# Adding beta to x inside the aggregation, and choosing two experts per token partly between the gate stage's copies

**Profiler page.** How to read it: one execution, slowest core, us unless ns; L and a number is a source line. 1 busy time by engine, 2 the same in 40 slices (tenths; PEclk the granted TensorE clock), 3 DMA queues, 4 the chain that set the end, 5 groups by cost and what they waited for, 6 DMA issues and landing times.

```text
span 1545.8 us, 31973 instructions
## 1 busy us (share of the span) xinstructions
PE 1172.7 (76%) x9909; PEld 778.4 (50%) x9909; DVE 1204.4 (78%) x2024; ACT 995.4 (64%) x2086; POOL 600.4 (39%) x561
## 2 busy tenths in 40 slices
PE   3048309999999999999999999303289999999300
PEld 2035205555555555555555557302278888888200
DVE  7999978777777767777776655889778888888497
ACT  5747866666666666666666667007668888888365
POOL 2000018444334433444443201701067777777310
PEclk9579759999999999999999999757599999999755
DMA  8012351110111111011111100637799999999797
GB/s 239 0 35 82 111 172 40 40 42 28 41 40 41 42 40 41 18 42 40 41 29 40 33 0 26 210 107 250 245 330 313 324 324 319 318 321 322 233 365 257
DMA packets 144024, 214.10 MB, mean 139 GB/s; under 512 B 29812, under 2 KB 110219, under 8 KB 143828
## 3 DMA queue, kind: packets, MB, share of 16 engines
q1 hardware_dynamic: 126666, 166.02, 32.4%
q0 software_dynamic: 15936, 45.91, 9.5%
q10 hardware_dynamic: 1330, 1.05, 0.4%
HBM read 114.07 MB, written 41.46 MB: 101 GB/s over the span
## 4 chain that ended last, share of the span: by engine, by line
PE 58%; DVE 23%; ACT 7%; DMA 6%; SPq 3%; issue 2%; POOL 0%; ACTq 0%; DVEq 0%; POOLq 0%
PE ps L1276 36%; PE ps L1266 9%; PE ps L1377 5%; PE ps L1389 5%; ACT arena L1162 4%; DVE keys L667 4%; DVE keys L666 4%; DMA arena<-xb_d 2%; ACT arena L1166 1%; DVE keys L820 1%; DVE arena L949 1%; PE ps L1313 1%; DVE arena L693 1%; DVE stats L642 1%; ACT arena L1151 1%
## 5 line engine op out<-in xcount | busy, mean ns | idle before, releaser
L1276 PE MATMUL ps<-arena 128*128 128x512 f16 x2548 | 654.4, 379 | 0.0
L1106 ACT ACTIVATE arena<-ps 128x512 f16<-128x512 f32 x637 | 379.8, 597 | 233.6 <-PE ps L1266 230.8
L743 DVE TENSOR_TENSOR arena<-kp,arena 128x1664 f16<-128x1664 f16 x196 | 225.2, 1149 | 121.0 <-PE ps L1266 65.4
L1276 PEld LDWEIGHTS ps<-arena 128*128 128x128 f16 x2548 | 222.7, 98 | 151.4 <-issue 0.8
L1266 PEld LDWEIGHTS ps<-arena 128*128 128x128 f16 x2548 | 195.8, 98 | 146.1 <-DVE arena L743 4.1
L1266 PE MATMUL ps<-arena 128*128 128x128 f16 x2548 | 246.5, 219 | 3.9 <-DVE arena L743 3.9
L743 DVE TENSOR_TENSOR arena<-listed,arena 128x1664 f16<-128x1664 f16 x196 | 231.5, 1181 | 0.0
L1162 ACT ACTIVATE arena<-ps,b1s,back 128x128 f32<-128x128 f32 x452 | 180.5, 449 | 64.6 <-DVE arena L949 43.0
L393 POOL DMA_INDIRECT xr<-yn_d,token x113 | 131.7, 1166 | 138.9 <-DVE target L920 71.5
L1377 PE MATMUL ps<-arena,keys 128*128 128x128 f16 x2616 | 165.1, 220 | 4.7 <-DMA keys<-arena 4.6
L1389 PE MATMUL ps<-arena 128*128 x904 | 165.7, 326 | 0.7 <-DVE arena L949 0.4
(11 more groups left out here) (267 smaller groups left out, 1590.6 us busy)
## 6 DMA issues: line engine op xcount, KB each, us to landing
keys<-arena SPq DMA_DIRECT2D x109, 512.0 KB
keys<-in_L_ffn_w_dram SPq DMA_DIRECT2D x44, 512.0 KB, 3.7
arena<-in_L_ffn_b_dram SPq DMA_DIRECT2D x113, 128.0 KB
arena<-y_d SPq DMA_DIRECT2D x101, 128.0 KB, 2.4
arena<-in_L_ffn_w_dram SPq DMA_DIRECT2D x16, 512.0 KB, 10.1
y_d<-arena SPq DMA_DIRECT2D x49, 128.0 KB, 1.8
yn_d<-arena SPq DMA_DIRECT2D x1, 6272.0 KB, 20.2
xb_d<-arena SPq DMA_DIRECT2D x1, 6272.0 KB, 19.9
```

The source lines that it names most:

```text
L743: last = V.tensor_tensor(hot[:, part, :].rearrange("p g (v w) -> p g v w", w=4), values.rearrange("p (g v w) -> p g v w", g=1, w=4).to_bro ...
L1106: A.activation(aT[:, g, :], ps[:, (u * NG + g) % 3, :], ACT.Copy).then_inc(s_at, 1)
L1276: last = T.matmul(ps[:, 3 + u, :], aT[:, g, j * 128:(j + 1) * 128], yk[:, g * 4 + j, :], start=g == j == 0, stop=g == NG - 1 and j == 3)
```

**Timings so far.**

| what | value |
|---|---|
| measured, median of 3 (lowest to highest) | 1543.11 us (1541.82 to 1544.47) |
| the profiled execution's own time / its span | 1547.51 us / 1545.8 us |
| busy over the span: PE, DVE, ACT, POOL | 76%, 78%, 64%, 39% |
| chain that ended last: PE, DVE, ACT, DMA | 58%, 23%, 7%, 6% |
| TensorE busy in 560 to 925 us (aggregation) | 365.00 of 365.00 us |
| TensorE busy in 925 to 980 us (end of aggregation, gate stage) | 53.04 of 55.00 us |
| TensorE busy in 980 to 1014 us (search) | 0.00 of 34.00 us, granted clock 0.55 |
| VectorE busy in 980 to 1014 us | 33.55 of 34.00 us |
| store of x + beta, 6272 KB, from issue to landing | 19.9 us |

**Computes.**

```python
def layernorm(x, eps=1e-5):            # no gamma, no beta
    return (x - x.mean(-1)) / sqrt(x.var(-1) + eps)

# x: 6250 x 256 fp32; src, dst: 200000 edges, sorted by dst
h = layernorm(x)
agg = segment_sum(h[src], dst, 6250)
x = x + ((agg + h) @ W1 + b1) @ W2 + b2             # W1 256x512, W2 512x256

xn = layernorm(x)
logits = xn @ gate_w + gate_b                       # 16 experts
vals, idx = top_k(logits, 2); p = softmax(vals)
expert(e, t) = relu(t @ w1[e] + b1[e]) @ w2[e] + b2[e]    # 256 -> 512 -> 256
y = xn + sum_k p[k] * expert(idx[k], xn)
out = x + (layernorm(y) * gamma + beta)
```

**Change tried.** GpSimd makes x + beta tile by tile inside the aggregation. At tile S it waits until VectorE has finished tile S - 2 and writes x + beta of that tile to a buffer of its own, not over x. SyncE stores each such tile (128 KB) as it comes, and the loop of 49 additions and the one large store behind the gate stage are gone. The search is cut in two: the first 32 tiles are searched in ten parts, one behind each of ten of the last thirteen copies of the gate stage, and the other 17 tiles after the last logits. The reload of the first group for the last stage is cut into fourteen transfers of one tile, spread over fourteen chunks.

```diff
+            def with_beta(r, S):                       # GpSimd
+                pool.wait_ge(s_x1, r * NT + S + 1 + TU)
+                pool.wait_ge(s_parked[S % TU], (r * turns(S % TU) + S // TU) * 16 + 16)
+                apart(pool)
+                P.tensor_tensor(xr[:, S % TU, :], x_sb[:, S, :], bet, ALU.add).then_inc(s_xb, 1)
+
             with pool.Fori(0, rounds) as r:
                 pool.wait_ge(s_next, r + 1)
                 for S in range(NT):
...
                     P.tensor_tensor(x_sb[:, S, :], x_sb[:, S, :], tmp[0], ALU.add).then_inc(s_self, 1)
+                    if S >= 2:
+                        with_beta(r, S - 2)
+                with_beta(r, NT - 2)
+                with_beta(r, NT - 1)
...
-            pool.wait_ge(s_gam, 32)
-            pool.wait_ge(s_yn, NT)
-            with pool.Fori(0, NT) as t:
-                nc.gpsimd.tensor_tensor(x_sb[:, DS(t, 1), :].rearrange("p a f -> p (a f)"),
-                                        x_sb[:, DS(t, 1), :].rearrange("p a f -> p (a f)"), bet[:, :], ALU.add
-                                        ).then_inc(s_xb, 1)
...
+            def park(r, S, u):                         # SyncE
+                sp.wait_ge(s_xb, r * NT + S + 1)
+                sp.dma_start(xb_d[DS(S * NP, NP), :], xr[:, u, :]).then_inc(s_parked[u], 16)
...
-            sp.wait_ge(s_xb, NT)
-            sp.dma_start(xb_d.rearrange("(t p) f -> p t f", p=NP), x_sb).then_inc(s_parked, 16)
...
-                if j == 3 * UR:
-                    reload(0)
+                if 0 <= j - 3 * UR < 2 * GR:
+                    k, t = divmod(j - 3 * UR, GR)
+                    sp.dma_start(own[0][k][:, t, :], (yn_d, xb_d)[k][t * NP:(t + 1) * NP, :]).then_inc(s_back[0], 16)
...
+            def highest(a, b, bank, k, part):          # VectorE
+
+                n, these = b - a, slice(a, b)
+                one = chosen[:, :, k * NT + a:k * NT + b].rearrange("p e t -> p t e")
+                values = masked[:, these, :] if k else logits[:, these, :]
+                if part == 0:
+                    if k == 0:
+                        link(V.tensor_tensor(values, ps[0:NP, bank, 0:n * X].rearrange("p (t e) -> p t e", e=X), over_tiles(gb[:, :], n), ALU.add))
+                    link(V.tensor_reduce(best[:, k, these], values, AX.X, ALU.max))
+                elif part == 1:
+                    link(V.tensor_tensor(one, values, over_experts(best[:, k, these], n), ALU.is_equal))
+                elif part == 2:
+                    link(V.scalar_tensor_tensor(one, one, -64.0, over_tiles(eix64[:, :], n), ALU.mult, ALU.add))
+                elif part == 3:
+                    link(V.tensor_reduce(which[:, k, these], one, AX.X, ALU.min))
+                else:
+                    link(V.tensor_tensor(one, over_tiles(eix[:, :], n), over_experts(which[:, k, these], n), ALU.is_equal))
+                    if k == 0:
+                        link(V.scalar_tensor_tensor(masked[:, these, :], one, -3.0e38, logits[:, these, :], ALU.mult, ALU.add))
+
             for t in range(NT):
                 evacuate(t, t % len(GB), t < len(GB))
+                if t == NT - 13:
+                    dve.wait_ge(s_lg, 32)
+                    dve.wait_ge(s_con2, 7)
+                    dve.wait_ge(s_gw, 32)
+                if NT - 13 <= t < NT - 3:
+                    highest(0, 32, 2, (t - NT + 13) // 5, (t - NT + 13) % 5)
 
             dve.wait_ge(s_lg, NT)
...
             for k in range(2):
...
+                for part in range(5):
+                    highest(32, NT, 3, k, part)
```

More of the change, by code:

```diff
@@ L231, in prog @@
         gam = carve(F, NP)
-        bet = carve(F, NP)
+        bet = listed[0:NP, 3456:3456 + F]
         GB = (0, 1, 4, 5, 6)
@@ L281, in prog @@
             sem(n) for n in ("s_ct", "s_xh", "s_xl", "s_l1", "s_hs", "s_hh", "s_hl", "s_ffn", "s_eo"))
-        s_eb = sem("s_eb")
         s_sum, s_bound, s_root, s_scales = (sem(n) for n in ("s_sum", "s_bound", "s_root", "s_scales"))
         s_stg = [sem(f"s_stg{u}") for u in range(8)]
-        s_whi, s_wlo, s_parked = sem("s_whi"), sem("s_wlo"), sem("s_parked")
+        s_whi, s_wlo = sem("s_whi"), sem("s_wlo")
+        s_parked = [sem(f"s_parked{u}") for u in range(TU)]
         s_back = [sem(f"s_back{u}") for u in range(4)]
@@ L291, in prog @@
         s_ob = [[sem(f"s_ob{h}{k}") for k in range(2)] for h in range(2)]
-        s_sqr, s_y, s_v3, s_std3, s_sh3, s_norm, s_fin, s_xb = (
-            sem(n) for n in ("s_sqr", "s_y", "s_v3", "s_std3", "s_sh3", "s_norm", "s_fin", "s_xb"))
+        s_sqr, s_y, s_v3, s_std3, s_norm, s_fin, s_xb = (
+            sem(n) for n in ("s_sqr", "s_y", "s_v3", "s_std3", "s_norm", "s_fin", "s_xb"))
         block = ctx.enter_context(nc.Block())
@@ L357, in _ @@
             pool.wait_ge(s_keys, 16)
+            pool.wait_ge(s_gam, 16)
+            for u in range(TU):
+                pool.sem_inc(s_parked[u], 16)
+            def with_beta(r, S):
[3 more added lines that the diff above has]
+                P.tensor_tensor(xr[:, S % TU, :], x_sb[:, S, :], bet, ALU.add).then_inc(s_xb, 1)
             with pool.Fori(0, rounds) as r:
@@ L444, in _ @@
             sp.dma_start(eb1q[:, :], eb1.rearrange("e (c n) -> (e c) n", c=128 // X)).then_inc(s_eb1, 16)
+            sp.dma_start(bet, beta.rearrange("(a n) -> a n", a=1).to_broadcast([NP, F])).then_inc(s_gam, 16)
             sp.wait_ge(s_z, 2)
@@ L465, in own_tile, with three_tiles @@
                 sp.dma_start(nat[:, u, :], y_d[DS(S * NP, NP), :]).then_inc(s_nat[u], 16)
-            def tiles_of(r):
[L468 to L474, removed]
+            def park(r, S, u):
+                sp.wait_ge(s_xb, r * NT + S + 1)
+                sp.dma_start(xb_d[DS(S * NP, NP), :], xr[:, u, :]).then_inc(s_parked[u], 16)
+            def three_tiles(r, e, parks):
+                for u in range(TU):
+                    own_tile(r, e * TU + u, u)
+                    if parks:
+                        park(r, (e - 1) * TU + u, u)
+                for a, w in enumerate((ew1, ew2)):
+                    sp.wait_ge(s_sq, (r * X + e) * 2 + a + 1)
+                    sp.dma_start(wld[a], w[DS(e, 1), :, :].rearrange("e (p c) n -> p (e c n)", p=128)
+                                 ).then_inc(s_wld[a], 16)
+            def tiles_of(r):
+                three_tiles(r, 0, False)
+                with sp.Fori(1, X) as e:
+                    three_tiles(r, e, True)
                 sp.wait_ge(s_self, r * NT + NT)
                 sp.dma_start(nat[:, 0, :], y_d[(NT - 1) * NP:NT * NP, :]).then_inc(s_nat[0], 16)
+                for u in range(TU):
+                    park(r, NT - 1 - TU + u, u)
+                park(r, NT - 1, 0)
             sp.wait_ge(s_first, 1)
@@ L498, in _ @@
             sp.dma_start(gam[:, :], gamma.rearrange("(a n) -> a n", a=1).to_broadcast([NP, F])).then_inc(s_gam, 16)
-            sp.dma_start(bet[:, :], beta.rearrange("(a n) -> a n", a=1).to_broadcast([NP, F])).then_inc(s_gam, 16)
             sp.dma_start(b1r, eb1.rearrange("e (a n) -> (e a) n", a=HA)).then_inc(s_b1r, 16)
+            for u in range(TU):
+                sp.wait_ge(s_parked[u], rounds * (16 * turns(u)) + 16)
             sp.wait_ge(s_yn, NT)
             sp.dma_start(yn_d.rearrange("(t p) f -> p t f", p=NP), yn).then_inc(s_ynd, 16)
-            sp.wait_ge(s_xb, NT)
-            sp.dma_start(xb_d.rearrange("(t p) f -> p t f", p=NP), x_sb).then_inc(s_parked, 16)
             sp.wait_ge(s_erow, 1)
@@ L528, in _ @@
             sp.wait_ge(s_wlo, X)
-            sp.wait_ge(s_parked, 16)
             for j in range(NCH):
@@ L799, in evacuate, with over_tiles, over_experts @@
                 V.tensor_copy(ynT[u], ps[:, GB[u], 0:FH * NP].rearrange("p (a n) -> p a n", a=FH)).then_inc(s_ynE, 1)
+            def over_tiles(a, n):
+                return a.rearrange("p (t e) -> p t e", t=1).to_broadcast([NP, n, X])
+            def over_experts(v, n):
+                return v.rearrange("p (t e) -> p t e", e=1).to_broadcast([NP, n, X])
+            def highest(a, b, bank, k, part):
[16 more added lines that the diff above has]
+                        link(V.scalar_tensor_tensor(masked[:, these, :], one, -3.0e38, logits[:, these, :], ALU.mult, ALU.add))
@@ L801, in _ @@
             for t in range(NT):
                 evacuate(t, t % len(GB), t < len(GB))
-            dve.wait_ge(s_lg, NT)
-            dve.wait_ge(s_con2, 7)
-            dve.wait_ge(s_gw, 32)
-            def over_tiles(a, n):
-                return a.rearrange("p (t e) -> p t e", t=1).to_broadcast([NP, n, X])
-            def over_experts(a):
-                return a.rearrange("p (t e) -> p t e", e=1).to_broadcast([NP, NT, X])
-            after(V.tensor_tensor(logits[:, 0:32, :], ps[0:NP, 2, :].rearrange("p (t e) -> p t e", e=X), over_tiles(gb[:, :], 32), ALU.add))
@@ L815, in _ @@
```

(30 more changed lines are left out.)

**Predicted.** Behind the gate stage VectorE alone was taken to set the time, in the aggregation TensorE. Terms of -15.3, -3 and +1 gave about -17 us, so 1526 us, range 1520 to 1534.

**Outcome.** The edit saved 1.0% of the run time.

| | before | changed |
|---|---|---|
| median of 4 executions (lowest to highest) | 1543.79 us (1541.82 to 1545.94) | 1529.77 us (1528.2 to 1533.3) |
| ratio, 95% interval | | 0.9897 (0.9879 to 0.9916) |
| span of the profiled execution | 1545.8 us | 1526.0 us |

The changed kernel is faster: 14.0 us by the medians, 15.9 us by the ratio, with an interval of 13 to 19 us.

The account below looks back on a forecast made before the run.

Parts of the forecast that it names:

- main term: Search behind the gate stage: without GpSimd's 49 additions VectorE's first comparison no longer waits, 15.3 us saved.
- the gain of the cut search: Gate stage and search: gate grows about 8 us, 7 us of search remain, against 17.8 us whole; 3 us saved.
- the 1 us allowed for the aggregation: Aggregation: VectorE's one-hots may be held up by GpSimd's extra addition per tile; 1 us lost.
- locked out by GpSimd: Search's first comparison: GpSimd's additions keep VectorE out at the memory both use, 16.86 us against 1.60.
- The 24 us feared: Aggregation: 49 additions push one-hots 0.5 us each beyond their slack, 24 us back, 1550 us; chance of slower 0.03.
- The sum: Whole kernel: -15.3 - 3 + 1, about -17 us.
- The small stores and the spread reload: Stores of single tiles and the last stage's reload in pieces: cost nothing visible.

**Why the prediction was right.**

It said 1526 us, with a range of 1520 to 1534; 1529.77 was measured. Its main term was read from rows of the kernel before and held. One reading was too general, the gain of the cut search was put 1 us too high, and the 1 us allowed for the aggregation came out at 0.8 by another way than the one named.

- **The main cause.** The kernel is faster because VectorE's first comparison of the search no longer waits for GpSimd's 49 additions of beta: it took 16.86 us before, where its twin in the second pass took 1.60. The prediction read it so and priced their removal at 15.3 us. That is shown: with the beta move alone the comparison took 1.60 us, and gate stage and search 15.3 us less; with the 49 additions put back on dead rows, and no large store behind them, it took 16.77 us and the kernel 16.1 us longer (1550.83 against 1534.69); with a store of 6272 KB in their place it took 1.60 us. GpSimd was busy 39% of the span and has 0% of the chain that ended last; its cost showed in one operation of another engine.
- **The step that was too general: "locked out by GpSimd".** It was taken to hold wherever the additions ran. With the search cut alone and the additions left where they were, the kernel took 1533.95 us against 1545.62, where I had expected 1553: the comparison, begun 6.5 us into the additions, took 1.40 us. The comparison was shut out only where the additions had run undisturbed for 10.8 us or more; why is not known. The forecast didn't suffer, since the additions were gone. But the two halves of the change don't add up: each alone recovers most of the same 15 us, in the traces 15.3 us for the beta move and 13.9 for the cut search (74.75 to 60.83), 17.3 together.
- **Two SBUF inputs.** The copies out of PSUM stayed at 0.42 us and the reduction at 0.97 beside the same additions; the comparison, with two inputs in SBUF, didn't. The Trainium skill, "SBUF — State Buffer", section "Who interferes with whom", says that such a VectorE instruction contends with a GpSimd instruction that reads SBUF, and that one with at most one SBUF input, outside the 2-port perf modes, does not. The trace agrees for these three. With the additions held back until 44 of 49 tiles had logits, though, an operation with one SBUF input was slowed too, a TENSOR_SCALAR of 16 elements from 0.18 to 0.65 us; which mode it ran in, the trace doesn't show. The same page of the Trainium skill, section "SBUF: two separate sides", says that whichever of the two engines starts first gets the pair of ports they share for the whole instruction. The comparisons that took 0.2 to 0.3 us longer fit that; where they took 16.6 to 21.9 us, some 22 to 30 additions went by first (one each 0.68 us), more than one instruction.
- **The cut search.** The prediction let the gate stage grow by 8 us and left 7 us of search behind it. In the traces the gate stage, from the statistics to the first operation behind the last logits, went from 41.65 to 49.76 us, 8.1 more, and the rest took 7.7 us; together 15.8 us stand against the 17.8 us of an unhindered whole search, a gain of 2.0 us where 3 were forecast. A part of 512 elements took 1.11 us, not 1.05.
- **The aggregation.** One more addition per tile was allowed 1 us, for one-hots held up. The statistics were ready 0.8 us later, but not for that reason. The one-hots were busy 38.9 us longer, out of VectorE's idle time; TensorE's wait for them stayed at 3 to 4 us, and its work on the tiles took as long as before (from 234.4 to 931.0 us, 234.3 to 930.9 before). Most of the 0.8 us is one operation of VectorE behind the last tile, which took 1.32 us instead of 0.73 and ended with a GpSimd iota that the last addition had pushed back. So the size of this term was right by luck. The 24 us feared from one-hots that come late for TensorE didn't come.
- **The sum.** 17.3 less 0.8 is 16.5 us, against the 17 forecast; the medians say 14.0, the ratio 15.9 with an interval of 13 to 19 us that holds it. The 2 to 3 us that the medians lack lie within what executions differ by.
- **The small stores and the spread reload** were said to cost nothing visible; the chunks took 332.9 to 334.7 us with the spread reload and 332.4 to 335.8 with the old one.

**What to carry to other kernels.**

An operation that takes ten times as long as its twin in the same chain is the first thing to look up: what ran on the other engines between its start and its end, and what ended just before it did. Here it was GpSimd's loop, itself never slowed. Move such element-wise work of GpSimd's to a stage where another engine is the limit and VectorE has idle time, in single pieces between waits, as was done here; a loop of dozens back to back beside a chain of VectorE operations with two SBUF inputs was the bad place. To start the loop later didn't cure it: it cost 7 us in the operations behind the search. And measure the halves of a change apart: two remedies for one wait are worth little more than one.

**What the runs showed that I had not expected.**

- GpSimd's back-to-back additions (one each 0.68 us, 33.5 us in all) let VectorE's two-input operation in, at 0.2 to 0.3 us more, if they had run undisturbed for up to 6.5 us, and then paid for it themselves (41.8 us in all with the cut search, 50.7 with the additions held back); after 10.8 us or more they kept it out to their end, for up to 21.9 us. The size of the operation (512 or 784 elements) made no difference, nor did an earlier contest.
- Additions that outlast the search cost in small operations too: one of 16 elements in the ranks took 0.65 us instead of 0.18 with the additions held back, and the stage 7 us more.
- Executions of one kernel here lie up to 10 us apart (1535.2 to 1545.2 us with the additions held back). In one profiled execution the time was lost ahead of the aggregation, where the change does nothing: the aggregation began at 240.6 us, in the nine others at 233.6 to 237.3, and the statistics were ready at 946.03 us against 937.5 to 941.4. Differences of 2 us between kernels were read from stages of the traces, not from the times.
